# A GNN layer with residual and layer norm: an explicit drain on GpSimd at the end of each node block

## The chip, the cores and the metric

One core of a Trainium2 chip runs the whole kernel. The metric is the time of one execution on the device, in microseconds (us); smaller is better. TensorE (PE) multiplies matrices, VectorE (DVE) and ScalarE (ACT) work on rows and tiles, GpSimd (POOL) fills constants, computes small powers and issues the indirect transfers (gathers and scatters), SyncE (SP) issues the plain ones.

## What is computed

10000 nodes with 512 features each, 5000 edges sorted by destination. From the reference, cut:

```python
row, col = (edge_index[0], edge_index[1])
edge_feature = jax.nn.silu(edge_rbf @ We1 + be1) @ We2 + be2
msg = edge_feature * x[col]
agg = jax.ops.segment_sum(msg, row, num_segments=N_NODES)
return x + (jax.nn.silu(agg @ Wn1 + bn1) @ Wn2 + bn2)
...
edge_index = jnp.stack([src, dst])
x = _layernorm(x + _L0_gnn_ref(x, edge_attr_128, ...), axis=-1)
```

`src` names the node that a message is summed into and `dst` the node whose features it is multiplied with. Only nodes that receive a message need the second pair of matrices on their own sum; all others get the same update from `agg` = 0.

## The kernel before

The kernel has one program per engine, written by hand, with semaphores between them. Matrices are split into a high and a low part (`..._hi`, `..._lo`), and three products stand for one in fp32.

**Edge rounds.** Ten rounds `m` of four tiles `j` compute the 5000 messages: two matrix layers on the edge attributes, times the gathered rows of `x`. GpSimd gathers those rows (`gather_dst`, L436) and scatters each message tile into `msg_rows` in HBM, in the order of the nodes (`scatter_msg`, L471 and L476). These are 40 gathers and 40 scatters.

**Node blocks.** `BLOCKS` = 10 blocks `m` of 512 sorted messages follow. TensorE turns them (L1034), VectorE sums runs of equal nodes by a scan (L1467), and two matrix layers follow (L1059 to L1064, L1092 to L1097), with ScalarE and VectorE making the high and low parts in between (L773, L783, L785 and L1135). VectorE adds the residual to each tile, takes mean and variance and hands `out_var` to GpSimd (L1527). GpSimd raises it to the power -1/2 (`rstd_out`, L550), VectorE makes `out_shift` from it (L1533), ScalarE normalises the rows (L792) and GpSimd scatters them to the output (`scatter_out`, L557). The rows of `x` for a block come by four gathers (`gather_own`, L493).

**Base rows.** All 10000 rows also get the update for `agg` = 0, in units `u` of 512 rows that run beside both phases (`base_step` on each engine). The first `PLAIN` = 11 units are stored by plain transfers of SP (L319). The later ones are scattered by GpSimd with an index that leaves out the rows that a message reaches (L510). Their power is L503 on GpSimd, from `base_var` (L1251).

**The order on GpSimd in a node block** is fixed by its loop: in block 1 only, a wait until the plain stores of units 7 to 10 have landed; `rstd_out` of the block before; the four gathers for the next block; four base scatters; four output scatters of the block before; the power for the next base unit. Block 0 has no output scatters and no base scatters; its GpSimd part is four gathers and a power. Block 9 has no gathers and three base scatters, and behind the loop the four tiles of the last block are finished one by one.

**The end.** SP waits for every output scatter (L405) and for the last base units, each engine then leaves its block by a drain, which stands in the trace under L72, and the engines meet at semaphores. SP's waits on the scatters stand under L229 (`wait_base_landed`).

The index of the ten blocks and what each GpSimd transfer counts are in the code below. GpSimd issues `be2_row` (L441), 40 gathers of L436, 40 message scatters, 40 gathers of L493, 35 base scatters and 40 output scatters.

Of the kernel before, what the change touches and what calls it, by code (L numbers as in the profile page):

```python
# [18 lines left out]
def gnn_kernel(nc, x, src, dst, attr_T, we1, be1, we2, be2, wn1, bn1, wn2, bn2, out):  # L19
# [21 lines left out]
    BLOCKS = -(-E // M)  # L41
# [30 lines left out]
    with ExitStack() as ctx:  # L72
# [116 lines left out]
        def need(eng, name, count):  # L189
            if count > 0:  # L190
                eng.wait_ge(s[name], count)

        def tick_of(m, j, second=False):
            return J * m + j + (SECOND if second else 0)

        def unit_at(tick, step):
            at = [u for u in range(UNITS) if STEP_TICK[u].get(step) == tick]
            assert len(at) < 2
            return at[0] if at else None
# [13 lines left out]
        def unit_rows(u, k):  # L213
            return max(0, min(P, N - u * M - k * P))

        def unit_tiles(u):
            return sum(unit_rows(u, k) > 0 for k in range(J))
# [7 lines left out]
        def wait_base_landed(eng, u):  # L225
            if u < PLAIN:
                eng.wait_ge(base_plain[u % RING], 16 * (u // RING + 1))
            else:
                eng.wait_ge(base_stored[u % RING],  # L229
                            16 * sum(unit_tiles(v) for v in range(u % RING, u + 1, RING) if v >= PLAIN))  # L230
# [22 lines left out]
        def tiles_of(m):  # L253
            return range(J) if m < BLOCKS - 1 else (J - 1, *range(J - 1))
# [155 lines left out]
        def _(pool):  # L410
# [74 lines left out]
            def gather_own(m):  # L485
                if m < 4:
                    pool.wait_ge(msg_out[xs_slot(m)], messages_out(xs_slot(m)))
                    if xs_slot(m) == xd_slot(ROUNDS - 1):
                        pool.wait_ge(s["late_out"], 16 * LATE_TILES)
                else:  # L490
                    pool.wait_ge(out_stored[xs_slot(m)], stored_out(m - 4))
                for j in range(J):
                    pool.indirect_dma_start(  # L493
                        out=rows[:, xs_slot(m), j, :], out_offset=None, in_=x,
                        in_offset=bass.IndirectOffsetOnAxis(ap=own_index[:, J * m + j:J * m + j + 1], axis=0),
                    ).then_inc(rows_in[xs_slot(m)], 16)

            def base_step(tick):
                u = unit_at(tick, "pow")
                if u is not None:  # L500
                    pool.wait_ge(s["base_var_ready"], u + 1)
                    need(pool, "base_rows", J * (u - 1))
                    nc.gpsimd.tensor_tensor(base_rstd[:, u % 2, :], base_var[:, u % 2, :], minus_half[:, :], ALU.pow  # L503
                                            ).then_inc(s["base_rstd_ready"], 1)
                u = unit_at(tick, "store")
                if u is not None and u >= PLAIN:
                    for k in range(unit_tiles(u)):
                        pool.wait_ge(s["base_rows"], J * u + k + 1)
                        n = unit_rows(u, k)
                        pool.indirect_dma_start(  # L510
                            out=out, in_=base[0:n, u % RING, k, :], in_offset=None,
                            out_offset=bass.IndirectOffsetOnAxis(ap=base_index[0:n, J * u + k:J * u + k + 1], axis=0),
                            bounds_check=N - 1, oob_is_err=False).then_inc(base_stored[u % RING], 16)
# [30 lines left out]
            def rstd_out(m, g):  # L544
                parts = groups_in_second(m)
                pool.wait_ge(s["out_var_ready"], m + g + 1)
                if g == 0:
                    need(pool, "out_rows", J * (m - 1))
                w = parts[g]
                nc.gpsimd.tensor_tensor(out_rstd[:, m % 2, w], out_var[:, m % 2, w], minus_half[:, w], ALU.pow  # L550
                                        ).then_inc(s["out_rstd_ready"], 1)

            def scatter_out(m, j):
                pool.wait_ge(s["out_rows"], J * m + 1 + tiles_of(m).index(j))
                n = edge_rows(m, j)
                t = J * m + j
                pool.indirect_dma_start(  # L557
                    out=out, in_=rows[0:n, xs_slot(m), j, :], in_offset=None,
                    out_offset=bass.IndirectOffsetOnAxis(ap=store_index[0:n, t:t + 1], axis=0),
                    bounds_check=N - 1, oob_is_err=False).then_inc(out_stored[xs_slot(m)], 16)  # L560

            for m in range(BLOCKS):
                if m == 1:
                    for u in range(PLAIN - RING, PLAIN):
                        wait_base_landed(pool, u)
                if m:
                    rstd_out(m - 1, 0)
                base_step(tick_of(m, 0, True))
                if m + 1 < BLOCKS:
                    gather_own(m + 1)  # L570
                base_step(tick_of(m, 1, True))
                for j in range(J):
                    if m:
                        scatter_out(m - 1, j)
                    if j >= 2:
                        base_step(tick_of(m, j, True))
            last = BLOCKS - 1
            first, second, third, fourth = tiles_of(last)
            rstd_out(last, 0)
# [1042 lines left out]
```

## Time and profile before

| | us |
|---|---|
| median of 3 runs | 449.81 (449.13 to 450.4) |
| the profiled execution, own time | 449.6 |
| its span | 447.9 |
| TensorE busy | 419.6 |
| VectorE busy | 360.6 |
| ScalarE busy | 307.3 |
| GpSimd busy | 285.1 |

The span runs from the first to the last instruction that the profiler recorded; the execution's own time is 1.7 us longer. "Busy" leaves out waits, semaphores, branches and drains: these are records of an engine's queue, marked with a q (POOLq). A row of the timeline gives start, duration, engine, line and operation, and in square brackets the idle time before it and what ended it; "issue" means that the profile shows nothing it waited for. The duration of an indirect transfer on GpSimd is the writing of its descriptors; its data lands later.

### The profile page before, as it was taken

What the parts mean: (1) busy time and instruction counts of PE and PEld (TensorE: products, weight loads), DVE (VectorE), ACT (ScalarE), POOL (GpSimd) and SP (SyncE); (2) the same over time, 40 slices, a digit from 0 to 9 for tenths busy, and PEclk for the clock granted to TensorE, in tenths of its full rate; (3) what the DMA queues carried; (4) which work ended last, traced back from release to release, by engine and by line L of the source; (5) the groups of instructions that cost most, each with busy time, mean ns of one, the idle gap of its engine ahead of it and who ended that gap; (6) DMA issues with size and microseconds to landing.
All of it is one profiled execution on the core that took longest, in us unless ns stands there. A gap on an engine that the chain in (4) does not pass through costs nothing.

```text
span 447.9 us, 6535 instructions
## 1 busy us (share of the span) xinstructions
PE 419.6 (94%) x2076; PEld 339.3 (76%) x2076; DVE 360.6 (81%) x856; ACT 307.3 (69%) x561; POOL 285.1 (64%) x261
## 2 busy tenths in 40 slices
PE   7899999999999998979999999999999999999960
PEld 5677888888876676768877888888888888878850
DVE  4995878889999888866969796979797897968460
ACT  6664577978867978554586958585867768685720
POOL 6878378888888866650057775747474747474660
PEclk9999999999999999989999999999999999999995
DMA  7697668799999998697299956565655444232110
GB/s 235 189 297 191 129 205 251 219 337 293 311 326 269 396 307 258 166 298 287 91 313 373 312 188 235 188 211 168 236 162 197 151 151 139 85 120 106 58 69 38
DMA packets 47224, 95.79 MB, mean 214 GB/s; under 512 B 16769, under 2 KB 21121, under 8 KB 44374
## 3 DMA queue, kind: packets, MB, share of 16 engines
q1 hardware_dynamic: 19668, 50.59, 33.7%
q0 software_dynamic: 27104, 44.77, 32.4%
q8 instruction: 16, 0.26, 0.2%
q14 instruction: 18, 0.15, 0.1%
q10 hardware_dynamic: 418, 0.02, 0.1%
HBM read 59.00 MB, written 42.02 MB: 226 GB/s over the span
## 4 chain that ended last, share of the span: by engine, by line
PE 59%; DVE 19%; ACT 6%; DMA 6%; issue 5%; POOL 2%; POOLq 0%; SPq 0%; DVEq 0%; ACTq 0%
PE y_bank L1059 7%; PE y_bank L1064 7%; PE y_bank L1060 7%; PE z_bank L1097 4%; PE z_bank L1092 4%; PE z_bank L1093 4%; PE s_bank L1034 3%; PE z_bank L869 3%; PE z_bank L879 3%; PE z_bank L870 3%; DVE rows L1162 2%; PE s_bank L1092 2%; DVE base L1203 2%; PE s_bank L1093 2%; PE s_bank L1097 2%
## 5 line engine op out<-in xcount | busy, mean ns | idle before, releaser
L1135 DVE TENSOR_TENSOR act_lo<-silu,act_hi 128x500 fp32r<-128x500 f32 (+2 forms) x80 | 53.3, 676 | 47.7 <-ACT silu L785 35.5
L869 PE MATMUL z_bank<-we_lo,act_hi 128*125 128x512 f32 x160 | 64.7, 404 | 3.5 <-ACT z_bank L628 3.5
L476 POOL DMA_INDIRECT msg_rows<-rows,pos_int x37 | 51.3, 1385 | 19.4 <-issue 15.3
L436 POOL DMA_INDIRECT rows<-in_x,dst_int x40 | 54.3, 1358 | 13.7 <-issue 11.5
L870 PE MATMUL z_bank<-we_hi,act_hi 128*125 128x512 f32 x160 | 63.0, 394 | 0.0
L677 ACT ACTIVATE base<-base,base_shift,base_rstd 128x512 f32<-128x512 f32 (+1 forms) x79 | 59.8, 813 | 3.9 <-DVE base_shift L1256 3.9
L503 POOL TENSOR_TENSOR base_rstd<-base_var,minus_half 128x4 f32<-128x4 f32 x20 | 24.5, 1223 | 58.6 <-DVE base_var L1251 58.4
L1059 PE MATMUL y_bank<-act_hi,wn_lo 128*128 128x512 f32 (+1 forms) x152 | 59.4, 391 | 1.2 <-ACT silu L785 1.2
L1060 PE MATMUL y_bank<-act_hi,wn_hi 128*128 128x512 f32 (+1 forms) x152 | 59.0, 388 | 0.0
L773 ACT ACTIVATE act_hi<-agg_T 128x512 fp32r<-128x512 f32 (+1 forms) x40 | 24.9, 623 | 48.4 <-DVE agg_T L1467 48.4
L557 POOL DMA_INDIRECT out_rows<-rows,store_index x40 | 42.4, 1061 | 13.6 <-issue 9.2
L493 POOL DMA_INDIRECT rows<-in_x,own_index x40 | 42.0, 1051 | 11.1 <-issue 10.6
L1467 DVE TENSOR_TENSOR_SCAN agg_T<-mask,agg_T,s_bank 128x512 f32<-128x512 bf16 (+1 forms) x36 | 43.9, 1243 | 2.0 <-PE s_bank L1034 2.0
L510 POOL DMA_INDIRECT out_rows<-base,base_index x35 | 37.4, 1069 | 11.8 <-issue 10.1
L879 PE MATMUL z_bank<-we_hi,act_lo 128*125 128x512 f32 x160 | 44.5, 396 | 0.5 <-DVE act_lo L1135 0.4
L648 ACT ACTIVATE squares<-base,base_centre 128x512 bf16<-128x512 f32 (+1 forms) x57 | 40.6, 716 | 5.5 <-DVE base_centre L1212 4.7
L1092 PE MATMUL z_bank<-wn_lo,act_hi 128*128 128x512 f32 (+1 forms) x108 | 43.2, 400 | 0.0
L1093 PE MATMUL z_bank<-wn_hi,act_hi 128*128 128x512 f32 (+1 forms) x108 | 42.2, 390 | 0.0
L1064 PE MATMUL y_bank<-act_lo,wn_hi 128*128 128x512 f32 (+1 forms) x152 | 40.6, 389 | 0.0
L607 ACT ACTIVATE act_hi<-y_bank,be_col 128x500 fp32r<-128x500 f32 x38 | 25.6, 674 | 20.4 <-PE y_bank L849 15.7
L783 ACT ACTIVATE act_hi<-y_bank,bn_col 128x512 fp32r<-128x512 f32 (+1 forms) x40 | 27.1, 678 | 17.9 <-PE y_bank L1064 12.9
L1203 DVE SCALAR_TENSOR_TENSOR base<-base,row_half 128x512 f32<-128x512 f32 (+1 forms) x57 | 36.9, 684 | 2.5 <-DMA base<-in_x 2.5
(216 smaller groups left out, 1050.5 us busy)
## 6 DMA issues: line engine op xcount, KB each, us to landing
base<-in_x SPq DMA_DIRECT2D x19, 1024.0 KB, 7.4
out_rows<-base SPq DMA_DIRECT2D x11, 1024.0 KB, 7.7
msgs<-msg_rows SPq DMA_DIRECT2D x8, 1024.0 KB, 8.3
attr<-in_edge_attr SPq DMA_DIRECT2D x10, 250.0 KB, 8.6
base<-in_L_gnn_We SPq DMA_DIRECT2D x4, 256.0 KB, 5.5
base<-in_L_gnn_Wn SPq DMA_DIRECT2D x1, 1024.0 KB, 5.3
msg_rows<-squares SPq DMA_DIRECT2D x1, 1024.0 KB, 6.5
msgs<-in_L_gnn_Wn SPq DMA_DIRECT2D x1, 1024.0 KB, 12.5
```

Source lines behind the costliest of these rows:

```text
L436: pool.indirect_dma_start(out=rows[0:RP, xd_slot(m), j, :], out_offset=None, in_=x, in_offset=bass.IndirectOffsetOnAxis(ap=dst_int[:, J * ...
L476: pool.indirect_dma_start(out=msg_rows[:, :], in_=rows[0:RP, xd_slot(m), j, :], in_offset=None, out_offset=bass.IndirectOffsetOnAxis(ap=po ...
L677: nc.scalar.activation(t, t, ACT.Identity, bias=base_shift[0:n, u % 2, k:k + 1], scale=base_rstd[0:n, u % 2, k:k + 1]).then_inc(s["base_ro ...
L869: pe.matmul(bank, hi[:, k, :], we2_lo[:, k, :], start=False, stop=False, skip_group_check=True)
L870: pe.matmul(bank, hi[:, k, :], we2_hi[:, k, :], start=False, stop=False, skip_group_check=True)
L879: mm = pe.matmul(bank, lo[:, k, :], we2_hi[:, k, :], start=False, stop=(k == C - 1), skip_group_check=True)
L1059: pe.matmul(bank, wn1_lo[:, k, w], act_hi[:, 0, k, e], start=(k == 0), stop=False)
L1060: pe.matmul(bank, wn1_hi[:, k, w], act_hi[:, 0, k, e], start=False, stop=False)
L1064: mm = pe.matmul(bank, wn1_hi[:, k, w], act_lo[:, 0, k, e], start=False, stop=(k == C - 1))
L1092: pe.matmul(bank, act_hi[:, 1, k, w], wn2_lo[:, k, :], start=(k == 0), stop=False)
L1093: pe.matmul(bank, act_hi[:, 1, k, w], wn2_hi[:, k, :], start=False, stop=False)
L1135: nc.vector.tensor_tensor(target, whole, high.bitcast(F32), ALU.subtract).then_inc(s[name], 1)
```

## The change

Behind each node block but the last, GpSimd executes a drain. It holds GpSimd until its earlier instructions and the transfers that it has issued are complete. Nothing else differs.

```diff
@@ -574,6 +574,9 @@
                         scatter_out(m - 1, j)
                     if j >= 2:
                         base_step(tick_of(m, j, True))
+                if m < BLOCKS - 1:
+
+                    pool.drain()
             last = BLOCKS - 1
             first, second, third, fourth = tiles_of(last)
             rstd_out(last, 0)
```

## Rows read from the trace of the kernel before

**Rows 1.** The page's head: span, busy time by engine
```profile
span 447.9 us, 6535 instructions
...
PE 419.6 (94%) x2076; PEld 339.3 (76%) x2076; DVE 360.6 (81%) x856; ACT 307.3 (69%) x561; POOL 285.1 (64%) x261
```

**Rows 2.** Busy time by stretch, node blocks: header, then three stretches
```profile
core 0: us, PE busy (x) PEld busy (x) DVE busy (x) ACT busy (x) POOL busy (x), PEclk, DMA share, GB/s
222.00:246.00 24.00, 22.72 (x106) 18.18 (x105) 19.96 (x45) 18.45 (x35) 14.47 (x14) 1.00 0.89 316
246.00:269.80 23.80, 23.80 (x114) 19.66 (x113) 20.51 (x45) 17.97 (x35) 16.33 (x15) 1.00 0.76 256
317.50:341.40 23.90, 23.90 (x114) 19.77 (x113) 20.16 (x45) 17.62 (x33) 14.86 (x14) 1.00 0.63 208
```

**Rows 3.** Timeline of GpSimd: its last instruction of the program
```profile
437.18 0.98 POOL L557 DMA_INDIRECT out_rows<-rows,store_index  x1 [0.61 <-issue]
```

**Rows 4.** Busy time by stretch, end of the program
```profile
438.00:440.00 2.00, 0.00 (x0) 0.00 (x0) 0.00 (x0) 0.00 (x0) 0.16 (x1) 0.50 0.29 110
440.00:442.00 2.00, 0.00 (x0) 0.00 (x0) 0.00 (x0) 0.00 (x0) 0.00 (x0) 0.50 0.00 0
```

**Rows 5.** Queue records under L72: duration ns min/median/max, first to last start us
```profile
L72 POOLq EVENT_SEMAPHORE  x2: 17/17/17, 447.7 to 447.8; - x2
...
L72 POOLq DRAIN  x1: 10673/10673/10673, 437.0 to 437.0; - x1
L72 SPq COMPARE_BRANCH  x1: 38/38/38, 440.0 to 440.0; - x1
L72 SPq DRAIN  x1: 7/7/7, 440.2 to 440.2; - x1
```

**Rows 6.** The same under L1611, the program's start: GpSimd's drain
```profile
L1611 POOLq DRAIN  x1: 169/169/169, 0.4 to 0.4; - x1
```

**Rows 7.** GpSimd's issues: count, median us from issue to landing
```profile
rows<-in_x,dst_int POOLq DMA_INDIRECT x40, 8.1
rows<-in_x,own_index POOLq DMA_INDIRECT x40, 3.8
out_rows<-rows,store_index POOLq DMA_INDIRECT x40, 3.4
msg_rows<-rows,pos_int POOLq DMA_INDIRECT x37, 9.1
out_rows<-base,base_index POOLq DMA_INDIRECT x35, 2.7
...
be_row<-in_L_gnn_be POOLq DMA_DIRECT2D x1, 256.0 KB, 5.8
...
msg_rows<-rows,pos_late POOLq DMA_INDIRECT x3, 6.7
```

**Rows 8.** Timeline of GpSimd at the end of a middle node block
```profile
313.11 0.98 POOL L557 DMA_INDIRECT out_rows<-rows,store_index  x1 [0.30 <-issue]
318.73 1.04 POOL L503 TENSOR_TENSOR base_rstd<-base_var,minus_half 128x4 f32<-128x4 f32 x1 [4.64 <-DVE base_var L1251]
320.60 1.01 POOL L550 TENSOR_TENSOR out_rstd<-out_var,minus_half 128x4 f32<-128x4 f32 x1 [0.83 <-DVE out_var L1527]
```

**Rows 9.** Timeline of VectorE in the same place
```profile
320.35 0.17 DVE L1527 TENSOR_SCALAR out_var<-out_mv 128x4 f32<-128x4 f32 x1
...
324.68 0.16 DVE L1533 SCALAR_TENSOR_TENSOR out_shift<-out_mv,out_rstd 128x4 f32<-128x4 f32 x1
```

**Rows 10.** Output scatters of L557: issue to landing
```profile
DMA to landing us min/median/max: 2.2/3.4/7.4
```

**Rows 11.** Timeline of GpSimd behind block 0
```profile
223.52 1.03 POOL L503 TENSOR_TENSOR base_rstd<-base_var,minus_half 128x4 f32<-128x4 f32 x1 [25.34 <-DVE base_var L1251]
229.03 1.32 POOL L550 TENSOR_TENSOR out_rstd<-out_var,minus_half 128x4 f32<-128x4 f32 x1 [4.48 <-DMA out_rows<-base]
```

**Rows 12.** Timelines of VectorE and TensorE behind block 0
```profile
230.38 0.16 DVE L1533 SCALAR_TENSOR_TENSOR out_shift<-out_mv,out_rstd 128x4 f32<-128x4 f32 x1 [0.90 <-POOL out_rstd L550]
...
235.99 0.50 PE L1097 MATMUL z_bank<-wn_hi,act_lo 128*128 128x512 f32 x1 [0.47 <-DVE act_lo L1135]
```

## The prediction

> **What bounds the kernel now.** I read the page's head first, then the busy time by stretch, then the queue records of the end of the program, then GpSimd's own rows at two block boundaries. The span is 447.9 us and TensorE is busy in 94% of it [rows 1]. In the node blocks it is busier still: 23.80 us of 23.80 in one stretch and 23.90 of 23.90 in another, at the full clock, while GpSimd is busy for 15 to 16 us [rows 2]. So a node block lasts as long as TensorE's matmuls, GpSimd has about 8 us of idle time in each, and any delay that reaches TensorE there is not won back. One stretch differs: around the boundary of blocks 0 and 1 TensorE does 22.72 of 24.00 us [rows 2].
>
> The end of the program is the other place. The last scatter's descriptors are written from 437.18 us for 0.98 us, so until 438.16 [rows 3]. DMA moves data until about 440 us and nothing after that [rows 4], and SP, which waits for every output scatter, leaves its block at 440.0 us [rows 5]. But GpSimd's closing drain, begun at 437.0 us, lasts 10.673 us, until 447.67, and the engines' last semaphore records stand at 447.7 and 447.8 [rows 5]. So for 7.6 us (447.67 - 440.0) nothing is computed and nothing is moved, and one engine's drain is all that is left. That is the time which this change can touch.
>
> **Is it a price per transfer?** GpSimd's first drain, at the start of the program, with no transfer issued yet, took 0.169 us [rows 6]. The last one stands behind 196 transfers of GpSimd (40, 40, 40, 37, 35, 3 and 1) [rows 7]. The two rows alone don't say whether the long one pays per transfer on its books or a lump once there is any. I take a price per transfer: the drain's length would then be work through a list, which would explain why it goes on when all data has landed. From 438.16 us, when the last transfer was written, to 447.67 it had 9.5 us. Spread over all 196 that is 0.049 us each. The trace doesn't show how many are still on the books by then; if only those after the first boundary are (196 - 89 = 107), it is 0.089 us. I take the middle, 0.069, and keep both ends.
>
> **The change, part by part.** It removes nothing and adds nine drains on GpSimd, one behind each of node blocks 0 to 8. No other engine's code changes.
>
> Eight of them (behind blocks 1 to 8) stand as in [rows 8]: the block's last scatter is issued at 313.11 us, the power for the base rows starts at 318.73 and ends at 319.77, and the next, out_rstd, starts at 320.60, because VectorE's out_var was ready only at 320.52 (320.35 + 0.17) [rows 9]. So 0.83 us are idle there already. A block issues 12 transfers (4 gathers, 8 scatters); by the drain the last is 6.7 us old, against a median of 3.4 us from issue to landing and 7.4 us at most [rows 7, 10], so all but a rare one has landed. Twelve cost 12 x 0.069 = 0.83 us (0.6 to 1.1 between the ends): just the idle time, at most 0.3 us more. Behind that is a second cover: out_rstd ends at 321.61 and VectorE uses it only at 324.68 (out_shift, directly behind an act_lo that ended there) [rows 8, 9]: 3.07 us of slack. What queues behind the drain on GpSimd, four gathers and eight scatters, has its own idle time of 4.64 us before the next base power [rows 8] to catch up in. Cost: 0. If that cover went, by a drain over 0.83 + 3.07 = 3.9 us, VectorE would stop at out_shift with TensorE's act_lo queued behind it.
>
> The ninth, behind block 0, is the one with a price. The base power ends at 224.55 us and GpSimd then waits 4.48 us for the landing of a plain store, until 229.03 [rows 11]. The drain runs inside that wait. But it is the first, with all that the edge phase issued before it: 1 + 40 + 40 and two times 4 gathers, 89 transfers, at 0.069 us 6.1 us, of which 1.7 stick out. Here nothing covers that: VectorE already waits 0.90 us for out_rstd, and TensorE 0.47 us for an act_lo of the same stretch [rows 12]. So +1.7 us. At the low end, 0.049, the drain is 4.3 us and fits; at 0.089 it is 7.9 and costs 3.4.
>
> The closing drain then has only 11 transfers behind the last inner one: 3 base scatters and 8 of output rows. They take 0.8 us, done while the last one lands, and the drain ends near 440.1 us instead of 447.67: -7.5 us. If they are handled only after the landing, it is -6.8.
>
> **Sum**: 449.6 (the profiled execution's own time) - 7.5 + 1.7 = 443.8; that execution is 0.2 below the median of 449.81, so **443.9** for the median. With the bounds of the price alone 442.3 to 446.
>
> [...]
>
> **The rivals.**
> (a) *The first drain takes the gain back.* Same mechanism, but with few transfers on the books at the end, so that each is dear. The gain is gone when the first drain lasts 4.48 + 7.5 = 12.0 us, at 0.135 us per transfer, which is 70 on the books; with a quarter of 196 it is 0.19 us, the first drain 17 us, and the kernel is 5 us slower, 455. For it: nothing excludes such a list. Against it: a whole indirect transfer, 128 rows long, is issued in about 1 us [rows 8], and a fifth of that for ticking one off is much. Between 447 and 455.
> (b) *A lump, not a price per transfer.* Any drain with transfers behind it costs the 7.6 us that the closing one spent after the landing. Then the end stays, the drain behind block 0 sticks out by 7.6 - 4.48 = 3.1 us and each of the other eight by 7.6 - 3.9 = 3.7: 449.8 + 3.1 + 29.6 = 482.5. It decides from 3.9 us per drain on. For it: the 0.169 us of the first drain [rows 6] was with no transfer at all, so it doesn't exclude a lump. Against it: nothing in the rows; it is the forecast's weakest point.
> (c) *Nothing changes.* The 7.6 us belong to leaving the program whatever the books hold, and an inner drain costs almost nothing. Then 449.8. For it: SP's closing drain took 7 ns [rows 5], so a drain as such can be free. Against it: in the same list GpSimd's alone is long.
> [...]
>
> **How the numbers follow.** Forecast with its own range of 442 to 446: 0.52. (a): 0.18, a third of it still faster than before, the rest level or slower. (b), with lesser lumps: 0.20. (c): 0.10. A measurement of this kernel can tell about 0.3%, 1.3 us, from no change. Faster: 0.52 + 0.06 and a little of the small lumps, 0.60. Same: (c) and a slice of (a), 0.13. Slower: 0.27. The range goes from the cheapest price with half a microsecond of spread, 441.8, through (c) to the dear end of (a), 454; left out are the full lumps of (b).
>
> **What would show it.** The closing drain should be about 3 us (437 to 440) and end within 0.5 us of SP's leaving. The drain behind block 0 should be 4 to 8 us, and the others 0.6 to 1.1 us each, in proportion 89 to 12. The pace of the blocks should stay 23.8 us with TensorE without a gap, and out_rstd should start at most 0.3 us behind out_var. I am wrong if the inner drains have all one length, if the eight come near 3.9 us, or if the closing one stays at 10 us.

## The result, and the profile after

The changed kernel takes 443.96 us (median of 6 runs, 442.77 to 444.41), the one before 449.18 us in its 6 runs: a ratio of 0.988, 95% interval 0.986 to 0.990. It is faster by 5.2 us. The profiled execution took 442.77 us, span 441.0. Medians here and below are over all runs of a kernel; the ratios leave out its slow executions, those more than 1.5% above its fastest.

The page's head, to be read beside [rows 1]:

```profile
span 441.0 us, 6544 instructions
...
PE 419.3 (95%) x2076; PEld 335.7 (76%) x2076; DVE 360.9 (82%) x856; ACT 307.3 (70%) x561; POOL 287.0 (65%) x261
```

Nine instructions more and the same work. The end of the program, the queue records under L72 of the changed kernel (as [rows 5]), and then GpSimd's last transfer (as [rows 3]):

```profile
L72 POOLq DRAIN  x1: 3357/3357/3357, 437.4 to 437.4; - x1
L72 SPq COMPARE_BRANCH  x1: 38/38/38, 440.5 to 440.5; - x1
```

```profile
437.66 0.98 POOL L557 DMA_INDIRECT out_rows<-rows,store_index  x1 [0.61 <-issue]
```

The closing drain lasts 3.36 us and not 10.67. It ends at 440.8 us, 0.3 behind SP's leaving at 440.5, where before it was 7.6. Both records begin some 0.2 us ahead of the last scatter, so the end is 7.3 us shorter (10.67 - 3.36).

The nine new drains in order of time (duration in ns, start in us):

```profile
L579 POOLq DRAIN  x1: 4600/4600/4600, 222.1 to 222.1; - x1
L579 POOLq DRAIN  x1: 6177/6177/6177, 246.2 to 246.2; - x1
L579 POOLq DRAIN  x1: 5718/5718/5718, 270.7 to 270.7; - x1
L579 POOLq DRAIN  x1: 5788/5788/5788, 295.1 to 295.1; - x1
L579 POOLq DRAIN  x1: 5642/5642/5642, 319.3 to 319.3; - x1
L579 POOLq DRAIN  x1: 5588/5588/5588, 343.3 to 343.3; - x1
L579 POOLq DRAIN  x1: 2131/2131/2131, 367.3 to 367.3; - x1
L579 POOLq DRAIN  x1: 2131/2131/2131, 390.7 to 390.7; - x1
L579 POOLq DRAIN  x1: 2132/2132/2132, 414.3 to 414.3; - x1
```

Each record begins with the base power in front of it (1.04 us), so 2.13 us is 1.09 behind the power. Three are as short as they should be; five, behind blocks 1 to 5, stand for 5.6 to 6.2 us. The timeline of GpSimd behind block 4, the place of [rows 8]:

```profile
317.59 0.98 POOL L557 DMA_INDIRECT out_rows<-rows,store_index  x1 [0.30 <-issue]
319.36 1.04 POOL L503 TENSOR_TENSOR base_rstd<-base_var,minus_half 128x4 f32<-128x4 f32 x1 [0.79 <-DVE base_var L1254]
325.11 1.01 POOL L550 TENSOR_TENSOR out_rstd<-out_var,minus_half 128x4 f32<-128x4 f32 x1 [4.71 <-issue]
```

The last scatter is now issued 1.8 us ahead of the power, not 5.6. It took 6.8 us to land:

```profile
DMA to landing us min/median/max: 6.8/6.8/6.8
```

317.59 + 6.8 = 324.4, and the drain ends at 325.0. So it waits for a young transfer. The other four do the same: each ends 0.5 us behind the landing of its block's last scatter, which took 6.3 to 7.4 us. SP had issued two loads of 1 MB (`base`, `msgs`) just before (timeline of SP):

```profile
314.58 0.37 SPq L344 DMA_DIRECT2D base<-in_x  x1
315.00 0.55 SPq L310 DMA_DIRECT2D msgs<-msg_rows  x1
```

Behind block 6 the last scatter is just as young, 1.8 us ahead of the power, but SP issues no load of `base` in that block, and the last one of `msgs` was issued 5.3 us before the scatter (360.32 us). It landed in 2.6 us, and the drain is one of the short ones. Timeline of GpSimd, and the landing of that transfer:

```profile
365.58 0.98 POOL L557 DMA_INDIRECT out_rows<-rows,store_index  x1 [0.30 <-issue]
```

```profile
DMA to landing us min/median/max: 2.6/2.6/2.6
```

Behind the five long drains out_rstd is late and VectorE stands, as behind block 1 (timeline of VectorE) and in sum (waits, 222 to 415 us; before, this wait was 0.9 us, once):

```profile
253.51 0.17 DVE L1536 SCALAR_TENSOR_TENSOR out_shift<-out_mv,out_rstd 128x4 f32<-128x4 f32 x1 [1.70 <-POOL out_rstd L550]
```

```profile
DVE out_shift L1536 <- POOL out_rstd L550: 7.7, 6, 1.7
```

TensorE no longer fills the stretches (as [rows 2]):

```profile
246.00:269.80 23.80, 23.46 (x111) 19.07 (x110) 19.38 (x44) 16.88 (x31) 14.85 (x14) 1.00 0.61 199
269.80:293.60 23.80, 23.52 (x111) 19.13 (x110) 19.50 (x44) 16.93 (x31) 15.28 (x15) 1.00 0.61 207
```

The cost can be read between two marks on GpSimd: the start of out_rstd behind block 0 and that of the base power behind block 8. Before, they stand at 229.03 us [rows 11] and 413.85, 184.8 apart; now at 227.65 and 414.34 us, 186.7 apart. First two rows of before, behind blocks 1 and 8, then two of the changed kernel:

```profile
247.61 1.05 POOL L503 TENSOR_TENSOR base_rstd<-base_var,minus_half 128x4 f32<-128x4 f32 x1 [0.79 <-DVE base_var L1251]
...
413.85 1.04 POOL L503 TENSOR_TENSOR base_rstd<-base_var,minus_half 128x4 f32<-128x4 f32 x1 [4.41 <-DVE base_var L1251]
```


```profile
227.65 1.33 POOL L550 TENSOR_TENSOR out_rstd<-out_var,minus_half 128x4 f32<-128x4 f32 x1 [4.46 <-DMA out_rows<-base]
...
414.34 1.04 POOL L503 TENSOR_TENSOR base_rstd<-base_var,minus_half 128x4 f32<-128x4 f32 x1 [4.42 <-DVE base_var L1254]
```

This **way through the blocks** is the yardstick of what follows, since it leaves out the edge phase, which varies: the base power behind block 0 starts at 221.46 us in one of the traces below and at 229.35 in another, though no instruction ahead of it differs between the two. So the account is -7.3 at the end and +1.9 in the blocks, -5.4 us; the medians differ by 5.2. The two profiled executions differ by 6.8. The remaining 1.4 us lie ahead of the base power behind block 0 (223.52 us before [rows 11], 222.16 now), where no instruction was changed. There the granted clock differs: 0.81 before and 1.00 now from 190 to 195 us, 0.85 and 1.00 from 195 to 200. That this alone makes the 1.4 us is not shown. Before, the clock was 0.50 in the stretch of the second row, behind one at 1.00 in which TensorE was busy for only 0.76 of 3.00 us; in the changed kernel both stretches have 1.00. The page's slices follow, of before and then of the changed kernel:

```profile
190.00:193.00 3.00, 0.76 (x6) 0.42 (x4) 2.48 (x3) 1.95 (x4) 2.68 (x3) 1.00 0.84 285
193.10:196.50 3.40, 3.40 (x10) 2.90 (x11) 3.40 (x4) 1.67 (x4) 2.61 (x4) 0.50 0.80 240
...
PEclk9999999999999999989999999999999999999995
```

```profile
PEclk9999999999999999999999999999999999999997
```

### The profile page after: what moved, and what is told of

Its sections match the earlier page's. It is cut to its first block, busy times and chain, and to the rows that moved or that the text cites. A ratio compares the mean times of both kernels' runs of the same rounds, so it can differ in the third digit from the quotient of the medians.

```text
span 441.0 us, 6544 instructions
## 1 busy us (share of the span) xinstructions
PE 419.3 (95%) x2076; PEld 335.7 (76%) x2076; DVE 360.9 (82%) x856; ACT 307.3 (70%) x561; POOL 287.0 (65%) x261
## 4 chain that ended last, share of the span: by engine, by line
PE 48%; DVE 19%; issue 10%; ACT 8%; DMA 7%; POOL 6%; POOLq 1%; DVEq 0%; SPq 0%; ACTq 0%
PE y_bank L1062 5%; PE y_bank L1067 5%; PE y_bank L1063 5%; PE z_bank L872 4%; PE z_bank L882 4%; PE z_bank L873 4%; PE z_bank L1100 3%; PE z_bank L1095 3%; PE z_bank L1096 3%; DMA base<-in_x 3%; DVE base L1206 3%; POOL out_rows L557 3%; DVE rows L1165 2%; DVE act_lo L1138 2%; PE s_bank L1037 2%
## 5 line engine op out<-in xcount | busy, mean ns | idle before, releaser
L557 POOL DMA_INDIRECT out_rows<-rows,store_index x40 | 42.4, 1059 | 13.6 <-issue 10.8
L493 POOL DMA_INDIRECT rows<-in_x,own_index x40 | 44.0, 1099 | 11.1 <-issue 10.5
L872 PEld LDWEIGHTS z_bank<-we_lo,act_hi 128*125 128x125 f32 x160 | 29.7, 185 | 13.8 <-ACT z_bank L631 5.7
```

Source lines behind the costliest of these rows:

```text
L557: pool.indirect_dma_start(out=out, in_=rows[0:n, xs_slot(m), j, :], in_offset=None, out_offset=bass.IndirectOffsetOnAxis(ap=store_index[0: ...
L872: pe.matmul(bank, hi[:, k, :], we2_lo[:, k, :], start=False, stop=False, skip_group_check=True)
```

## The experiments

Three questions: does a drain cost per transfer or a lump; which transfers count; and why do five drains overrun. Each edit is against the changed kernel. Times are compared only by their ratio to the kernel before, which ran beside each.

**One drain alone, behind block 8.**

```diff
-                if m < BLOCKS - 1:
+                if m == BLOCKS - 2:
                     pool.drain()
```

> One drain alone, behind block 8, with 185 transfers behind it. Price per transfer (from the changed kernel: 2.13 us for 12 transfers and 4.60 for 89, so 0.65 us + 0.032 each, after the 1.04 us power): the drain stands for about 7.7 us in the record (6.6 behind the power); it overruns the 3.9 us of cover by 2.7, the closing drain is as short as in the changed kernel (3.3 us); the kernel is 7.3 - 2.7 = 4.6 us faster than before. [...] Lump: the drain stands for 2.1 us as with 12 transfers, or for 7.6 us in both theories of a lump for many; the closing drain tells nothing more.

Measured: 447.82 us, ratio 0.995 (0.991 to 0.999). The closing drain is short (3.36 us). The inner one, and VectorE behind it:

```profile
L579 POOLq DRAIN  x1: 9915/9915/9915, 416.8 to 416.8; - x1
```

```profile
427.89 0.16 DVE L1536 SCALAR_TENSOR_TENSOR out_shift<-out_mv,out_rstd 128x4 f32<-128x4 f32 x1 [5.30 <-POOL out_rstd L550]
```

It stands 8.87 us behind the power and stops VectorE for 5.3 us. The cover that was forecast, 0.83 + 3.07 = 3.9 us, would have made that 5.0; it was 3.6. So the cover is nearly right and the price was too low. Of the 7.3 us of the end 5.3 are lost again, and the medians differ by 1.9. A lump of 2.1 or 7.6 us is out.

**One drain alone, behind block 0.**

```diff
-                if m < BLOCKS - 1:
+                if m == 0:
                     pool.drain()
```

> One drain alone, behind block 0 (89 transfers, 4.6 us, inside the wait for the plain stores), so that 107 are left for the closing drain. Price per transfer: it ends 0.65 + 0.032 x 107 = 4.1 us behind the last landing, scaled by the closing drain of before (7.6 us for 196, 0.038 each) 4.1 to 4.4 us; the kernel is 3.2 to 3.5 us faster than before. Books already cleared (rival): the closing drain is as long as before, 7.6 us behind the landing, and the kernel as slow as before. Lump whenever there are more than a block's transfers: the same as that rival.

Measured: 449.49 us, ratio 0.999 (0.996 to 1.002): no gain. The inner drain is 4.60 us again. The closing one is nearly as long as before, with 107 transfers behind it and not 196:

```profile
L72 POOLq DRAIN  x1: 9997/9997/9997, 437.4 to 437.4; - x1
```

It ends at 447.4 us; the last transfer was written by 438.6 (437.57 + 0.98), which leaves 8.8 us. This was the rival's result. Counted over 107 that is 0.082 us each. The 89 transfers of the early part had added next to nothing to the closing drain of before.

**Drains behind blocks 0, 6, 7 and 8.**

```diff
-                if m < BLOCKS - 1:
+                if m in (0, 6, 7, 8):
                     pool.drain()
```

> Drains only behind blocks 0, 6, 7 and 8, where the changed kernel's own were cheap. The drain behind block 6 has 72 transfers. Price per transfer: it stands for 1.04 + 0.65 + 2.3 = 4.0 us, 3.0 behind the power, inside the 3.9 us of cover; the end is short as in the changed kernel and the blocks run at the pace of before: 7.3 us faster than before, about 2 us faster than the changed kernel. If the five drains behind blocks 1 to 5 cost nothing (the 1.9 us longer way from block 0 to block 8 being chance): level with the changed kernel.

Measured: 443.88 us, ratio 0.986 (0.981 to 0.991). The 72 transfers behind block 6 cost far more than 4.0 us:

```profile
L579 POOLq DRAIN  x1: 7034/7034/7034, 372.2 to 372.2; - x1
```

Behind the power that is 5.99 us for 72, and 1.09 for 12: (5.99 - 1.09) / 60 = 0.082 us per transfer, with 0.11 left over (0.04 of it is the record's start ahead of the power). The overrun shows in the way through the blocks, 185.9 us (234.85 to 420.78), 1.1 above that of before. So the saving of the end is kept, but this choice of blocks is no better than the changed kernel.

**Without the drain behind block 1**, measured twice.

```diff
-                if m < BLOCKS - 1:
+                if m < BLOCKS - 1 and m != 1:
                     pool.drain()
```

> The changed kernel without its drain behind block 1. Theory of lasting lateness: that drain found GpSimd's last scatter 1.7 us old, overran, and from there on GpSimd was 4 us late in every block, so that each next drain again found young scatters that land late beside SP's 1 MB loads. Without it the drain behind block 2 overruns by about 1 us and those behind 3 to 8 stand for 2.1 us; VectorE's wait at out_shift (6.8 us in all) falls below 1 us; 1.5 us or more faster than the changed kernel. Rival: SP's loads make every drain of blocks 1 to 5 wait on its own account; then the four left stand for 5.6 us each as before and only a fifth of the cost, 0.4 us, is gone.

Measured: 442.17 us, ratio 0.981 (0.976 to 0.986). The four drains behind blocks 2 to 5:

```profile
L579 POOLq DRAIN  x1: 3126/3126/3126, 273.2 to 273.2; - x1
L579 POOLq DRAIN  x1: 2857/2857/2857, 297.4 to 297.4; - x1
L579 POOLq DRAIN  x1: 3223/3223/3223, 320.9 to 320.9; - x1
L579 POOLq DRAIN  x1: 3947/3947/3947, 344.8 to 344.8; - x1
```

They are 2.9 to 3.9 us where they were 5.6 to 5.8, though their code is the same. The way through the blocks is 184.9 us (231.23 to 416.11), that of before. VectorE's wait at out_shift is 0.9 us again. Taking away one drain removed the whole cost of five. The rival, a fixed price beside SP's loads for each, is out. It is not quite as forecast: they do not fall to 2.1 us. The one behind block 2 has 24 transfers to pay for, and the three behind it still wait for a last scatter that takes 7.0 to 7.7 us to land; but what is left fits into the cover.

The changed kernel had not run beside this one, so it was measured again, together with this one and the next:

> The changed kernel once more, beside the next two on one chip. Ratio to before 0.988, inner drains 4.6, five of 5.6 to 6.2 and three of 2.1 us, as in its first trace.

Measured: 445.87 us (441.95 to 449.35 in 12 runs), ratio 0.991 (0.987 to 0.995), the inner drains as at first.

> The changed kernel without its drain behind block 1, again. Theory of lasting lateness: 1.5 to 2 us faster than the changed kernel of the same call, ratio to before 0.983 to 0.985 (the 0.981 of its first measurement had a wide interval). Rival, no real difference: level with the changed kernel within 0.5 us.

Measured: 443.49 us, ratio 0.986 (0.981 to 0.990), way through the blocks 184.9 us. The direction is the same as in the first measurement, but the intervals of this pair overlap; the way through the blocks is the firmer evidence (184.9 twice, against 186.7 and 186.1 of the changed kernel, and 188.3 in the run with 125 rows below, where the drains are the same). The cost of the five drains thus varies from 1.3 to 3.5 us.

**Drains behind every second block**, measured twice.

```diff
-                if m < BLOCKS - 1:
+                if m % 2 == 0:
                     pool.drain()
```

> Drains behind blocks 0, 2, 4, 6 and 8 only. Late transfers cost 0.082 us each in a drain (7.03 us for 72: 1.04 us of power, 0.11 and 72 x 0.082), so 24 stand for 1.04 + 0.11 + 1.97 = 3.1 us where all have landed, 2.1 behind the power, inside the 3.9 us of cover; those behind 2 and 4 wait for landings and stand for 3 to 4 us. Level with the kernel without the drain behind block 1, within 0.5 us. If the overrun of each drain is what costs, not its place, it is that kernel's time minus 0.3 us.

Measured: 440.56 us, ratio 0.981 (0.977 to 0.985). The interval lies clear of that of the changed kernel measured beside it (0.987 to 0.995). The five drains in one row:

```profile
L579 POOLq DRAIN  x5: 3111/3111/4600, 221.4 to 411.7; - x5
```

Four of 3.11 us, with 24 transfers each: 2.07 behind the power, and 0.11 + 24 x 0.082 = 2.08. VectorE's wait at out_shift is 0.9 us, that of before, and TensorE is busy again for the whole of the stretches:

```profile
246.00:269.80 23.80, 23.80 (x114) 19.66 (x113) 20.48 (x46) 17.57 (x32) 15.91 (x15) 1.00 0.79 271
269.80:293.60 23.80, 23.80 (x113) 19.68 (x112) 19.80 (x44) 17.57 (x32) 14.53 (x15) 1.00 0.58 193
```

> Drains behind blocks 0, 2, 4, 6 and 8 once more. Ratio to before 0.981 to 0.983, about 2 us faster than the changed kernel; inner drains 4.6 and four of 3.1 us.

Measured: 441.54 us, ratio 0.981 (0.977 to 0.985). One of its four drains stood for 4.34 us and not 3.11, behind block 2, again a late landing (8.2 us), and stayed within the cover. This version beats both kernels. The end gives 7.3 us of its 8.4 to 8.5, and the rest is within the intervals, since its way through the blocks is that of before (184.8 and 184.9 us). It was forecast level with the kernel without the drain behind block 1 and came out 2.9 us faster than that one beside it; as their intervals overlap and their ways through the blocks are equal, no cause is shown for that.

**What the price depends on: eight transfers apart.** A second drain ahead of the first gathers of the node phase, so that the one behind block 0 has eight plain gathers behind it.

```diff
+            pool.drain()
             pool.wait_ge(s["own_ready"], 1)
             gather_own(0)
...
-                if m < BLOCKS - 1:
+                if m == 0:
                     pool.drain()
```

> A drain ahead of the first eight gathers of the node phase, and one behind block 0, so that the latter has just these 8 behind it: plain transfers (no bound on the index), over 128 partitions. The price per transfer was 0.038 us for the 89 behind block 0 (86 plain, mostly over 125 partitions) and 0.082 on the average of a block's 12 (4 plain, 8 with a bound, all over 128). Theory partitions: 8 x 0.082 + 0.11, with the power's 1.04, 1.8 us in the record. Theory bound: 8 x 0.037 + 0.11 + 1.04 = 1.45 us. The rest of the kernel isn't of interest; the added wait ahead of the gathers may cost some us.

Measured (448.43 us, one run): the drain behind block 0 is

```profile
L580 POOLq DRAIN  x1: 1806/1806/1806, 223.0 to 223.0; - x1
```

0.77 us behind the power, and 8 x 0.082 + 0.11 = 0.76. So a bound on the index plays no part: plain gathers cost 0.082 too. That left the theory that the edge phase's transfers are cheap because they span 125 partitions.

The other drain of this run, with the edge phase's 81 transfers behind it, has a reading of its own (GpSimd's last scatter ahead of it, then the drain):

```profile
186.69 1.57 POOL L471 DMA_INDIRECT msg_rows<-rows,pos_late  x1 [2.02 <-DVE rows L1166]
```

```profile
L541 POOLq DRAIN  x1: 7545/7545/7545, 186.5 to 186.5; - x1
```

That scatter landed 5.9 us after its issue, at 192.6, and the drain ended at 194.0 us: it waited for the landing, like the long ones above, and was busy for 1.4 us more. Where a drain waits for its last landing, the rest behind the landing is 0.5 us with 11 or 12 transfers and 1.0 with 24 (behind block 2, in the first run without the drain behind block 1): half the price, 0.041 us each. By that the 1.4 us stand for some 34 transfers, not 81, and 34 + 8 = 42, the count that the drain behind block 0 gives in the next experiment. This is an estimate from a few lengths, but by it the other 47 of the 89 no longer counted when the edge phase ended.

**125 rows in a late block.** Block 9's gathers take 125 rows; three rows of each of its tiles are left out.

```diff
-                        out=rows[:, xs_slot(m), j, :], out_offset=None, in_=x,
-                        in_offset=bass.IndirectOffsetOnAxis(ap=own_index[:, J * m + j:J * m + j + 1], axis=0),
+                        out=rows[0:RP if m == 9 else P, xs_slot(m), j, :], out_offset=None, in_=x,
+                        in_offset=bass.IndirectOffsetOnAxis(ap=own_index[0:RP if m == 9 else P, J * m + j:J * m + j + 1], axis=0),
```

> The changed kernel, but the four gathers for block 9, issued in block 8, take 125 rows each and not 128 (three rows of each tile of block 9 keep old data). The drain behind block 7 is the control, 2.13 us. Behind block 8: if a transfer over 125 partitions costs less in a drain (0.035 us, from 89 of the edge phase in 3.56 us behind the power), 4 x 0.047 = 0.19 us less, 1.94 us. If every transfer costs 0.082 us whatever its shape, 2.13 us again, and the drain behind block 0 was cheap because only some 42 of its 89 transfers were still on the books.

Measured (444.92 us, one run), behind block 8:

```profile
L579 POOLq DRAIN  x1: 2139/2139/2139, 416.5 to 416.5; - x1
```

2.14 us, and 2.13 for the control behind block 7. The shape doesn't matter for the price either. Every transfer on the books costs 0.082 us, and the drain behind block 0, 3.56 us behind the power, had (3.56 - 0.11) / 0.082 = 42 of its 89 on the books.

**Are old transfers dropped from the books?** One drain behind block 2 alone and, in a second kernel, `m == 3`, behind block 3 alone.

```diff
-                if m < BLOCKS - 1:
+                if m == 2:
                     pool.drain()
```

> One drain, behind block 2, with 113 transfers issued so far: 89 of the edge phase and the first gathers, and 24 late ones. Per-transfer price with none dropped from the books yet: 1.04 + 0.11 + 89 x 0.038 + 24 x 0.082 = 6.5 us in the record. [...]

> One drain, behind block 3, with 125 transfers issued so far. [...] If nothing is dropped: 1.04 + 0.11 + 3.4 + 3.0 = 7.5 us, longer than behind block 2.

Measured (one run each, 447.20 and 445.04 us), the drains:

```profile
L579 POOLq DRAIN  x1: 5092/5092/5092, 271.2 to 271.2; - x1
```

```profile
L579 POOLq DRAIN  x1: 6075/6075/6075, 293.7 to 293.7; - x1
```

Both expectations missed: each drain is 1.4 us shorter than its forecast with nothing dropped, 6.5 and 7.5 us. Behind block 3 it is longer than behind block 2 by 0.98 us, exactly 12 transfers, so nothing was dropped between the two. They end 3.2 and 5.0 us behind the landing of their block's last scatter, so no landing sets them. At 0.082 us each the books held 48 of 113 behind block 2 and 60 of 125 behind block 3. Twenty-four transfers after the 42 of block 0, 18 fewer are there than should be: some were dropped between blocks 0 and 2. The closing drains of the two confirm the price, with nothing dropped: 6.8 us for 83 transfers (0.11 + 83 x 0.082 = 6.9) and 5.9 for 71 (5.9).

All readings, in us behind the power or behind the last transfer's writing:

| drain | transfers since the last one | time | on the books at 0.082 |
|---|---|---|---|
| 8 gathers | 8 | 0.77 | 8 |
| one block | 12 | 1.09 | 12 |
| two blocks | 24 | 2.07 | 24 |
| behind block 6 | 72 | 5.99 | 72 |
| closing, after block 0 | 107 | 8.8 | 106 |
| behind block 0 | 89 | 3.56 | 42 |
| behind block 2 | 113 | 4.05 | 48 |
| behind block 3 | 125 | 5.03 | 60 |
| behind block 8 | 185 | 8.87 | 107 |
| closing, before | 196 | 9.5 | 115 |

Down to the fifth row the count is all there is, within one. In the last five, which reach back into the edge phase, 47 to 81 are missing. That old transfers leave the books as the program goes on is how I read it; no run shows the books themselves. When it happens and by what rule was not tried, nor whether a transfer over 125 partitions leaves them sooner, which the 125-row run, with four of them, can't tell.

## Why the prediction was right or wrong

The time, 443.96 us against 443.9, is nearly exact, but by luck: two terms of the sum were wrong, one 1.7 us too high and one 1.9 us too low, and their errors cancel.

**The end, -7.5 us: right.** Measured -7.3. (The tail of before, 447.67 - 440.0, is 7.7 us from these numbers, not 7.6; nothing hangs on it.) That the closing drain pays per transfer and not a lump is shown by the table, and rival (b) falls: drains of 0.77 to 8.87 us behind the power, and 0.082 us for each transfer. Rival (c) falls with the same rows: the closing drain took 10.67 us before and 3.36 after, so the long one doesn't belong to leaving the program as such.

**The price, 0.069 us for each, from 0.049 to 0.089.** It is 0.082, inside the bounds and nearer the upper one, which had 107 transfers on the books at the end; by the table it was 115 of the 196.

**The drain behind block 0, +1.7 us: wrong, it cost nothing.** The step that failed is "with all that the edge phase issued before it". Of the 89, 42 were on the books. It took 3.56 us behind the power, inside the wait for the plain store (4.46 us there now, 4.48 before). Had all 89 counted at the true price, it would have been 7.4 us. I took the same list to be full at the first drain and possibly trimmed at the last; it was trimmed at both (42 of 89, 115 of 196 by the table).

**The eight drains of the blocks, 0: wrong, +1.9 us.** The step that failed is the sentence that the last transfer is 6.7 us old by the drain. Five of the eight stood for 4.5 to 5.1 us behind the power, past the 3.9 us that the prediction named as a sign of being wrong. That was read in one middle block of a schedule without drains and carried to all eight. Three things were missing in it. Behind block 1 GpSimd had no such idle time even before: there the base power follows with 0.79 us of idle time behind the last scatter. The median landing of 3.4 us is over all blocks, while beside SP's loads of 1 MB, issued just then, a block's last scatter takes 6.3 to 7.4 us. And a drain that overruns makes the next block's transfers late as well, and so the next drain: behind blocks 2 to 5 they stood for 5.6 to 5.8 us with the one behind block 1 ahead of them, and for 2.9 to 3.9 without it. I had written that GpSimd would catch up within its own 4.64 us of idle time; but the drain at the end of the block asks for just this time. Taking away the one drain behind block 1 brought the blocks back to the pace of before, which shows the chain; that the loads of SP delay the landings is read from the traces (block 6 against block 4) and was not tried by itself.

**The cover of 3.9 us: nearly right.** 5.3 us of wait for a drain of 8.87 leave 3.6. Rival (a), the first drain that takes the gain back, did not come, though its mechanism is what made the single drain behind block 8 almost worthless (ratio 0.995) and the four behind 0, 6, 7 and 8 no better than the change.

## What to carry to other kernels

Look at GpSimd's closing drain beside the last landing: a tail that begins when the data is there and grows with the indirect transfers issued (here 5.9 us for 71, 6.8 for 83, 8.8 for 107, 9.5 for 196) can be paid in pieces where the engine idles: the nine drains took 7.3 us off the end and put 1.9 on the blocks. Place such a drain where the youngest transfer has landed in the schedule *with* the drain, and not in every iteration: here one that overran made the next four overrun too, and fewer, fuller ones that fit the cover (here five, four of them with 24 transfers and 2.1 us) were better than nine. A median landing time, 3.4 us here, says nothing of the transfers that are issued beside another engine's large load: 6.3 to 7.4 us beside SP's.

## What the runs showed of the hardware

A drain on GpSimd cost 0.11 us and 0.082 us per transfer on its books, whether gather or scatter, with or without a bound, over 128 partitions or, in one run of four gathers, 125, even when all data had long landed: the closing one of before ended 7.7 us behind SP's leaving. Where the last transfer had not landed, the drain ended 0.5 us behind the landing with 12 transfers, and 1.0 with 24. The durations repeat to a few ns (2131, 2131, 2132 in one trace, 3111 three times in another). Of transfers issued long before, some no longer count: 42 of 89, 48 of 113, 60 of 125, 107 of 185, 115 of 196. In the changed kernel a block's last scatter landed in 6.3 to 7.4 us beside SP's loads of `base` and `msgs` (1 MB each, behind block 5 0.5 and 1 MB) issued at most 3.1 us before it or just behind it, and in 2.6 us where the last load of `msgs` was 5.3 us old and none of `base` was issued.
